# Both ends of attention, and the order of VectorE's maxima and subtractions, in a fused tokenise-attend-route kernel

## The chip, the cores and the metric

The kernel runs on one core of one Trainium2 chip. The metric is the device time of one execution in microseconds. The core has five engines with their own instruction queues: TensorE (PE, with its weight loads as PEld), VectorE (DVE), ScalarE (ACT), GpSimd (POOL) and SyncE (SP, which only issues DMAs here). They meet through semaphores: an instruction waits until a counter has reached a value that another engine's finished instruction brings it to.

## The reference, cut to what matters

```
z = layernorm(patches(x))                       # 16 images, 36 patches each
z = layernorm(z @ W_proj + b_proj)
h = concat([cls, z] + pos_emb, txt)             # 16 images x 114 tokens x 256
n = layernorm(h); q, k, v = split(n @ w_attn.T) # 16 heads of 16
p = softmax(causal(q @ k.T * 16 ** -0.5))
h = h + (p @ v) @ w_proj.T
n = layernorm(h); probs = softmax(n @ gate_w)   # 8 experts
e = argmax(probs); w = probs[e]                 # one expert per token
h = h + w * (gelu(n @ w1[e] + b1[e]) @ w2[e] + b2[e])
```

## The kernel before

Three stages follow one another. **Tokeniser.** The patches are normalised, transposed and multiplied as six tiles (`patch_mm(0)` to `patch_mm(5)`); VectorE adds the bias, normalises (`tile_stats`) and adds the positions (`tile_rows`), and SyncE copies each finished tile into the rows of the images. TensorE also transposes the attention weights (`weight_T`) and the experts' bias `b1` (L903), and ScalarE copies these out of PSUM (L658, L664).

**Attention.** `attention(s, par)` exists once for each engine, and step s works on several images at once: scores and softmax of image f = s, the projections q, k, v of image n = s + 1, the transposed input of image s + 2, the output projection and residual of image b = s - 1, and the router's logits of image r = s - 2. Steps 0 to 3 and 12 to 16 are written out, and the steps between stand in a loop of two. The order on every engine is that of the code; nothing reorders it. The 16 heads of an image form four groups g of four heads, one PSUM bank each (banks 2 to 5). A causal mask is written into each bank first (TensorE's `mask`, ScalarE's `write_mask`), and the scores are added to it (L1018).

VectorE then finds the row maxima of each group (`largest`, L1512) and subtracts them for groups 1 to 3 (`subtract_largest`, L1519); the subtraction must see its own maximum finished, for which it waits on a semaphore. ScalarE exponentiates: group 0 straight from PSUM in four instructions with the negated maximum as bias (`exponentiate_scores`, L747), groups 1 to 3 in one instruction each (`exponentiate`, L753). TensorE transposes the probabilities (`probs_T`, L993). ScalarE copies groups 0, 1 and 3 out (`copy_pT`, L738) and VectorE group 2 (L1601). When all four are copied TensorE forms the row sums (L1075) and the products with v (L1082); VectorE takes the reciprocal of the sums (L1529). `project_qk` is L920, `project_v` L926, `norm_T` L912, the output projection L1037.

At three late steps VectorE has routing work besides: at step 14 (`choosing`) it picks the experts of images 0 to 12, at step 15 (`routing`, which is also the step with the last image's softmax) it computes the slots of their tokens and tags them for TensorE, whose matmuls (`tell`) turn them into row numbers, and at step 16 (`ending`) it reads these numbers (`read_tokens`, L1457 to L1463), after which GpSimd gathers the tokens of a block of 128 from DRAM (`load_block`, L576). Before the tell TensorE runs ten idle matmuls (`keep_awake(10, A)`, L836). VectorE's queue at the end of step 15 also holds the second layernorm of image 14: statistics (L1583, L1594), then the scaling (`ln2_norm`, L1496), between which GpSimd raises the variance to the power -1/2 (L521).

**Experts.** 22 blocks of 128 slots, each with one expert. Per block TensorE transposes the gathered tokens (`block_T`, L1096), multiplies by w1 (`hidden`, L1111, two halves of 16 matmuls) and by w2 (`down`, L1124). Blocks 0, 1 and 21 use w2 whole (`down_whole`, L1138); for the others ScalarE and VectorE split the activations and w2 into an upper and a lower part (`upper_w2` L792, `split_act` L1650 and L1652, `lower_w2` L1658) for three faster matmuls each. VectorE copies the transposed block (`copy_block`, L1636) and finishes it (`finish_block`, L1668 and L1673, which counts `blk_done`). A gather of block k waits for `blk_done` to reach k - 3. Blocks 4 to 19 are turns of a loop. While blocks 0 to 3 run, so does the second part of the routing: a `tell` of the remaining tokens (L1171) and one of the weights (L1184), each behind a tag on VectorE (L1452). Both ScalarE and TensorE stand in fixed order as well.

## Time and profile before

| | us |
|---|---|
| three runs | 364.02, 364.49, 365.88 |
| median | 364.49 |
| the profiled execution | 365.54 |
| its span, first to last instruction | 363.8 |
| PE busy | 338.1 (93%) |
| PEld busy | 299.7 (82%) |
| DVE busy | 286.6 (79%) |
| ACT busy | 212.2 (58%) |
| POOL busy | 108.1 (30%) |

The tokeniser takes the first 38 us of the span, the attention steps go from there to about 200, and the blocks fill the rest. The busy share of PE is high in all of them, so the idle stretches, the stretches with a low granted clock, and what ended each wait are what to look for.

### The profile page before, as it was taken

Reading aid. Unit: us, or ns where it says so; the run is one execution under the profiler, and the core shown is the slowest. Engines: PE = TensorE matmul, PEld = TensorE weight load, DVE = VectorE, ACT = ScalarE, POOL = GpSimd, SP = SyncE. Lnnn points to the kernel's source line nnn. Section 1 sums busy time; section 2 is a strip of 40 time slices with the busy share of each in tenths; the row PEclk is TensorE's granted clock in tenths of the full one; section 3 lists DMA queues with packets and bytes.
Section 4 is the critical chain, followed back from the end, with each engine's and each line's share of the span. In section 5 each row is a group of like instructions: output and inputs, shape, how many; then the busy total and the mean of one; then the engine's idle time right before and its main releaser. Section 6 shows DMA issues by size and latency. Waiting matters only on the chain.

```text
span 363.8 us, 9763 instructions
## 1 busy us (share of the span) xinstructions
PE 338.1 (93%) x3329; PEld 299.7 (82%) x3329; DVE 286.6 (79%) x583; ACT 212.2 (58%) x533; POOL 108.1 (30%) x192
## 2 busy tenths in 40 slices
PE   4799999999999999999978999799999999999991
PEld 2477777888888888888855989799999999999991
DVE  1886879999898989988997466868878878877870
ACT  1553377777676777777752455447657656566540
POOL 5452522222222222220003213205233234243231
PEclk9999999999999999999998999999999999999998
DMA  7462089910000000000018796727466575562000
GB/s 191 155 220 87 25 271 349 328 57 28 28 26 26 23 25 18 25 26 29 13 35 308 264 388 199 269 87 245 161 242 220 169 254 199 183 245 85 30 2 0
DMA packets 24350, 50.35 MB, mean 138 GB/s; under 512 B 2130, under 2 KB 14587, under 8 KB 24195
## 3 DMA queue, kind: packets, MB, share of 16 engines
q1 hardware_dynamic: 20699, 41.56, 34.3%
q0 software_dynamic: 2816, 7.64, 6.3%
q10 hardware_dynamic: 808, 0.79, 0.7%
q8 instruction: 16, 0.26, 0.3%
q14 instruction: 11, 0.09, 0.1%
HBM read 43.78 MB, written 6.62 MB: 139 GB/s over the span
## 4 chain that ended last, share of the span: by engine, by line
PE 78%; DVE 7%; DMA 4%; ACT 4%; issue 3%; POOL 1%; DVEq 0%; SPq 0%; POOLq 0%; ACTq 0%
PE bank L1111 18%; PE bank L1124 14%; PE bank L920 7%; PE bank L993 6%; PE bank L857 4%; PE bank L1018 4%; PE bank L1075 4%; PE bank L926 3%; PE bank L1082 3%; PE bank L1037 3%; DMA rows_room<-token_rows,from_row 2%; DMA experts<-in_x_dram 2%; ACT w_ring L738 2%; PE bank L1138 2%; PE bank L1096 1%
## 5 line engine op out<-in xcount | busy, mean ns | idle before, releaser
L1111 PE MATMUL bank<-blkT,w_ring 128*128 128x128 f32 x704 | 82.7, 275 | 0.0
L1111 PEld LDWEIGHTS bank<-blkT,w_ring 128*128 128x128 f32 x704 | 80.7, 192 | 0.1
L792 ACT ACTIVATE w_up<-experts 128x1024 fp32r x38 | 38.1, 1053 | 40.2 <-PE bank L1124 40.2
L802 ACT ACTIVATE rows_room<-bank,b1T 128x128 f32<-128x128 f32 x176 | 49.7, 365 | 15.3 <-PE bank L1111 14.7
L576 POOL DMA_INDIRECT rows_room<-token_rows,from_row x22 | 22.9, 1040 | 97.9 <-DVE blk_out L1673 92.3
L1124 PE MATMUL bank<-w_up,act_up 128*128 128x256 f32 x152 | 45.2, 298 | 1.9 <-DVE w_low L1658 1.9
L1658 DVE TENSOR_TENSOR w_low<-experts,w_up 128x1024 fp32r<-128x1024 f32 x38 | 44.7, 1217 | 0.0
L1124 PE MATMUL bank<-w_up,act_low 128*128 128x256 f32 x152 | 43.7, 287 | 0.0
L1124 PE MATMUL bank<-w_low,act_up 128*128 128x256 f32 x152 | 43.4, 286 | 0.0
L1512 DVE TENSOR_REDUCE smax<-bank 114x4 f32<-114x456 f32 x64 | 38.5, 624 | 2.5 <-PE bank L1018 0.9
L519 POOL TENSOR_TENSOR rs<-mv,eps 114x1 f32<-114x1 f32 (+1 forms) x31 | 6.0, 195 | 109.7 <-DVE mv L1594 89.6
L993 PE MATMUL bank<-ident,w_ring 114*114 114x114 f32 x256 | 32.1, 266 | 1.6 <-ACT w_ring L753 1.5
L753 ACT ACTIVATE w_ring<-w_ring 114x456 f32<-114x456 f32 x48 | 27.7, 580 | 8.6 <-DVE w_ring L1519 8.2
L1529 DVE RECIPROCAL work<-bank 128x228 f32<-128x228 f32 x16 | 25.3, 1581 | 8.6 <-PE bank L1075 8.6
L584 POOL DMA_INDIRECT out_dram<-blk_out,to_row x22 | 26.3, 1194 | 18.3 <-DVE blk_out L1673 12.8
L993 PEld LDWEIGHTS bank<-ident,w_ring 114*114 114x114 f32 x256 | 27.1, 138 | 5.3 <-ACT w_ring L753 2.7
L920 PE MATMUL bank<-work,attn_w 128*128 128x114 f32 x256 | 31.4, 276 | 0.0
L1124 PEld LDWEIGHTS bank<-w_up,act_up 128*128 128x128 f32 x152 | 29.4, 193 | 2.1 <-issue 2.1
L1650 DVE CAST act_up<-rows_room 128x1024 fp32r<-128x1024 f32 x19 | 13.6, 715 | 21.8 <-PE bank L1124 20.7
L920 PEld LDWEIGHTS bank<-work,attn_w 128*128 128x128 f32 x256 | 29.9, 192 | 0.7 <-ACT work L677 0.4
L1124 PEld LDWEIGHTS bank<-w_low,act_up 128*128 128x128 f32 x152 | 29.5, 194 | 0.0
L1124 PEld LDWEIGHTS bank<-w_up,act_low 128*128 128x128 f32 x152 | 29.3, 193 | 0.0
(182 smaller groups left out, 637.1 us busy)
## 6 DMA issues: line engine op xcount, KB each, us to landing
w_ring<-in_L_ffn_w_dram SPq DMA_DIRECT2D x22, 1024.0 KB, 5.2
experts<-in_L_ffn_w_dram SPq DMA_DIRECT2D x8, 1024.0 KB, 12.6
token_rows<-work SPq DMA_DIRECT2D x16, 228.0 KB
experts<-in_x_dram SPq DMA_DIRECT2D x3, 576.0 KB, 6.7
rows_room<-in_txt_dram SPq DMA_DIRECT2D x1, 1232.0 KB
attn_w<-in_L_ffn_b_dram SPq DMA_DIRECT2D x1, 1024.0 KB, 9.4
experts<-in_L_tok_W_proj_dram ACTq DMA_DIRECT2D x2, 384.0 KB, 5.7
experts<-in_L_attn_w_attn_dram SPq DMA_DIRECT2D x1, 768.0 KB, 4.8
```

What stands on the lines that cost most here:

```text
L576: pool.indirect_dma_start(out=blk_in[:, k % RING, :], out_offset=None, in_=token_rows[0:known * T, :], in_offset=bass.IndirectOffsetOnAxis ...
L584: pool.indirect_dma_start(out=out_rows, out_offset=bass.IndirectOffsetOnAxis(ap=to_row[:, k:k + 1].bitcast(U32), axis=0), in_=blk_out[:, k ...
L753: act.activation(probs[:, g, :, :], probs[:, g, :, :], ACT.Exp).then_inc(exp_done, 1)
L792: act.activation(w2_up[:, part, :], w2_sb[:, bass.ds(e, 1), part, :], ACT.Copy)\
L802: ins = act.activation(actT[:, par, c, :], bank[2 * par + c // 4][:, c % 4 * 128:(c % 4 + 1) * 128], ACT.Gelu, bias=b1T[:, bass.ds(e * FC ...
L920: ins = pe.matmul(A[:, m * T:(m + 1) * T], w_attnT[:, k, m * 128:(m + 1) * 128], xnT[:, par, k, :], start=(k == 0), stop=(k == EC - 1))
L993: ins = pe.matmul(bank[2 + g][0:T, i * T:(i + 1) * T], probs[:, g, i, :], ident[0:T, 0:T], start=(i == 0), stop=(i == HG - 1), is_transpos ...
L1111: ins = pe.matmul(bank[2 * par + n][:, j * 128:(j + 1) * 128], w1_now[:, slot, c, f * 128:(f + 1) * 128], blkT[:, par, c, :], start=(c == ...
L1124: ins = pe.matmul(bank[4 + par][:, 0:E], a[:, c, :], w[:, c, :], start=(c == 0 and n == 0), stop=(c == FC - 1 and n == 2))
L1512: dve.tensor_reduce(smax[:, g, :], bank[2 + g][0:T, 0:HG * T].rearrange("p (h t) -> p h t", h=HG), AX.X, ALU.max, negate=(g == 0)).then_in ...
L1529: dve.reciprocal(rsum, OX[:, EC * T:2 * EC * T]).then_inc(rsum_done, 1)
L1658: dve.tensor_tensor(w2_low[:, part, :], w2_sb[:, bass.ds(e, 1), part, :], w2_up[:, part, :].bitcast(F32), ALU.subtract).then_inc(w2_split, 1)
```

## The change

1. **Start.** TensorE runs the first half of `patch_mm(5)` directly after the last weight transposes, then `norm_T(0, 0)`, the other half, `project_qk(0, 0)`, three masks, `norm_T(1, 1)`, the `b1` transpose and the last mask. Before, the order was: `b1` transpose, `patch_mm(5)`, `norm_T(0, 0)`, three masks, `project_qk(0, 0)`, last mask, `norm_T(1, 1)`. ScalarE's copy of `b1` moves behind its copy of the second transposed input. VectorE's `tile_rows(5)` moves into step 0, behind the second maximum.
2. **Every step but the last softmax.** VectorE's order of largest(2), subtract(1), largest(3), subtract(2), subtract(3) becomes largest(2), subtract(1), subtract(2), largest(3), subtract(3).
3. **Last softmax (step 15).** VectorE subtracts nothing: all four maxima are negated and ScalarE exponentiates each group with four instructions from PSUM, between its copies. VectorE's routing work up to the tag now stands ahead of the residual's statistics. `keep_awake(10, A)` becomes `keep_awake(5, A)`.
4. **First blocks.** TensorE puts the first half of `hidden(2)` ahead of the tell of the late tokens. VectorE runs the weights' sums and tag before `copy_block(4, 0)`, and `split_act(3, 1)` and `lower_w2(3)` ahead of the late row numbers and of `finish_block(2)`.

```diff
             for g in range(4):
                 keep_wT(g)
-            act.wait_ge(wT_ps, 5)
-            act.activation(b1T[:, :], bank[6][:, 0:X * FC], ACT.Copy).then_inc(wT_copied, 1)
...
             copy_xnT(1, 1)
+            act.wait_ge(wT_ps, 5)
+            act.activation(b1T[:, :], bank[6][:, 0:X * FC], ACT.Copy).then_inc(wT_copied, 1)
             copy_v(0, 0)
...
-                if f is not None:
-                    exponentiate_scores()
-                    if n is not None:
-                        copy_q(n)
+                if f is not None and n is None:
+                    exponentiate_scores(0)
+                    exponentiate_scores(1)
+                    copy_pT(0)
+                    exponentiate_scores(2)
+                    copy_pT(1)
+                    exponentiate_scores(3)
+                    copy_pT(2, pT2_copied)
+                    copy_pT(3)
+                elif f is not None:
+                    exponentiate_scores(0)
+                    copy_q(n)
                     exponentiate(1)
                     exponentiate(2)
                     copy_pT(0)
                     exponentiate(3)
                     copy_pT(1)
-                    if n is None:
-                        copy_pT(2, pT2_copied)
                     copy_pT(3)
...
             weight_T(3)
-            pe.wait_ge(wT_copied, 3)
-            pe.wait_ge(ld_const, 32)
-            pe.transpose(bank[6][:, 0:X * FC], b1_nat[:, :], ident[0:X * FC, 0:X * FC]).then_inc(wT_ps, 1)
-            patch_mm(5)
-            pe.wait_ge(wT_copied, 5)
+            patch_mm(5, range(0, PC // 2))
...
             norm_T(0, 0)
+            patch_mm(5, range(PC // 2, PC))
+            pe.wait_ge(wT_copied, 4)
+            project_qk(0, 0)
             for g in range(NG - 1):
                 if g == 2:
                     pe.wait_ge(pz_biased, TILES - 1)
                 mask(g)
-            project_qk(0, 0)
+            norm_T(1, 1)
+            pe.wait_ge(ld_const, 32)
+            pe.transpose(bank[6][:, 0:X * FC], b1_nat[:, :], ident[0:X * FC, 0:X * FC]).then_inc(wT_ps, 1)
             pe.wait_ge(pz_biased, TILES)
             mask(NG - 1)
-            norm_T(1, 1)
...
-                        keep_awake(10, A)
+                        keep_awake(5, A)
...
             down_whole(0, 0, e, 1)
+            hidden(2, 2, [0])
             pe.wait_ge(tokens_tagged, 2)
             tell(OX[:, TELLS:TELLS + 2 * LATE], tagged2, B, 0, 2).then_inc(tokens_ps, 1)
-            hidden(2, 2)
+            hidden(2, 2, [1])
...
             tile_stats(TILES - 1)
-            tile_rows(TILES - 1)
...
                         largest(1)
+                        tile_rows(TILES - 1)
                     if routing:
                         compare_counts()
-                    largest(2)
-                    if routing:
+                        largest(2)
                         sum_full()
-                    subtract_largest(1)
-                    if routing:
                         end_full()
-                    largest(3)
-                    if routing:
+                        largest(3)
                         cap_full()
-                    subtract_largest(2)
-                    if routing:
                         compare_blocks(EARLY, early_end[0:1, 1:])
                         early_slots()
-                    subtract_largest(3)
-                    if routing:
                         count_ends(EARLY)
                         find_left_over()
                         keep_experts(0, EARLY)
+                    else:
+                        largest(2)
+                        subtract_largest(1)
+                        subtract_largest(2)
+                        largest(3)
+                        subtract_largest(3)
...
+                    if routing:
+                        keep_logits(r)
+                        own_slots(FIRST)
+                        sum_slots(FIRST)
+                        whole_slots(FIRST)
+                        part_slots(FIRST)
+                        cast_slots(FIRST)
+                        find_blocks(in_blk1, FIRST, 0, EARLY)
+                        find_slots(0, FIRST)
+                        tag(tagged1, in_blk1, 0, 2).then_inc(tokens_tagged, 1)
                     dve.wait_ge(resid_done, b + 1)
                     dve.bn_stats(six2[:, 1 - par, :], res).then_inc(ln2_chain, 1)
...
-            copy_block(4, 0)
             dve.wait_ge(l_exp, 2)
             sum_exps(second_part)
...
             tag(tagged2, in_blk2, 2, 2 + PIECES).then_inc(weights_tagged, 1)
+            copy_block(4, 0)
+            split_act(3, 1)
+            for half in range(2):
+                lower_w2(3, half, expert_of((0, 3), first))
...
             finish_block(2, 2, expert_of((0, 2), first))
-            split_act(3, 1)
-            for half in range(2):
-                lower_w2(3, half, expert_of((0, 3), first))
```

## Rows read from the trace of the kernel before

**Rows 1.** The page: chain that ended last, its shares by engine.
```profile
PE 78%; DVE 7%; DMA 4%; ACT 4%; issue 3%; POOL 1%; DVEq 0%; SPq 0%; POOLq 0%; ACTq 0%
```

**Rows 2.** Stretches: length, busy us by engine (instructions), PE's granted clock, DMA share, GB/s.
```profile
190.40:193.60 3.20, 3.20 (x25) 1.91 (x27) 2.47 (x5) 0.00 (x0) 0.00 (x0) 0.50 0.91 329
234.70:238.00 3.30, 3.30 (x18) 3.30 (x17) 0.88 (x3) 0.00 (x0) 0.00 (x0) 0.50 0.69 277
```

**Rows 3.** Waits, 70 to 180 us: total us, times, longest.
```profile
PEld bank L1075 <- ACT w_ring L738: 4.6, 8, 0.6
...
PEld bank L1075 <- DVE w_ring L1601: 2.2, 4, 0.7
```

**Rows 4.** Timeline of one loop step: start, us, engine, line, operation [idle before].
```profile
120.41 1.16 DVE L1519 TENSOR_TENSOR w_ring<-bank,smax 114x456 f32<-114x456 f32 x2
121.49 0.41 DVE L1575 TENSOR_TENSOR work<-bank,rows_room 114x256 f32<-114x256 f32 x1
121.93 0.43 DVE L1583 BATCH_NORM_STATS2 six<-work 114x6 f32<-114x256 f32 x1
...
123.01 0.62 DVE L1601 COPY w_ring<-bank 114x456 f32<-114x456 f32 x1
...
123.25 0.55 ACT L738 ACTIVATE w_ring<-bank 114x456 f32<-114x456 f32 x1 [0.26 <-PE bank L993]
```

**Rows 5.** Timeline, start of attention.
```profile
35.04 2.83 PE L857 MATMUL bank<-experts 128*96 128x256 f32 x12
...
36.06 0.42 DVE L1302 TENSOR_SCALAR work<-rows_room,mv,rs 114x256 f32<-114x256 f32 x1 [0.42 <-POOL rs L521]
...
38.60 2.04 PE L920 MATMUL bank<-work,attn_w 128*128 128x114 f32 x16
...
40.94 0.79 ACT L694 ACTIVATE work<-bank,in_pair 128x228 f32<-128x228 f32 x2
```

**Rows 6.** Timeline, ScalarE in step 1.
```profile
56.24 0.53 ACT L738 ACTIVATE w_ring<-bank 114x456 f32<-114x456 f32 x1
...
56.67 0.57 ACT L753 ACTIVATE w_ring<-w_ring 114x456 f32<-114x456 f32 x1
```

**Rows 7.** Timeline, last softmax to first gather.
```profile
184.00 1.10 ACT L747 ACTIVATE w_ring<-bank,smax 114x114 f32<-114x114 f32 x4
...
189.14 0.17 DVE L1594 BATCH_NORM_AGGREGATE mv<-six 114x2 f32<-114x6 f32 x1
...
189.66 0.55 POOL L521 TENSOR_TENSOR rs<-rs,minus_half 114x1 f32<-114x1 f32 x1
...
189.67 3.41 PE L836 MATMUL bank<-mask_bf,ident_bf 114*114 114x456 bf16 x10 [0.76 <-ACT w_ring L738]
...
192.13 0.26 DVE L1452 TENSOR_TENSOR tag_room<-in_blk,tags 114x104 bf16<-114x104 bf16 x1
...
193.45 0.16 DVE L1457 COPY token_of<-bank 128x4 f32<-128x4 f32 x1 [0.73 <-PE bank L958]
...
194.99 1.23 POOL L576 DMA_INDIRECT rows_room<-token_rows,from_row  x1 [4.78 <-DVE from_row L1463]
```

**Rows 8.** Timeline, first blocks.
```profile
213.35 0.57 PE L958 MATMUL bank<-tag_room,in_slot 114*128 114x36 bf16 x16 [0.56 <-DVE tag_room L1452]
...
228.05 2.00 ACT L792 ACTIVATE w_up<-experts 128x1024 fp32r x2 [1.95 <-PE bank L1124]
...
230.80 0.68 DVE L1650 CAST act_up<-rows_room 128x1024 fp32r<-128x1024 f32 x1
...
232.66 2.37 DVE L1658 TENSOR_TENSOR w_low<-experts,w_up 128x1024 fp32r<-128x1024 f32 x2
...
234.04 0.36 PE L1124 MATMUL bank<-w_up,act_up 128*128 128x256 f32 x1 [1.89 <-DVE w_low L1658]
```

**Rows 9.** Timeline, one gather and its block's transposes in the loop.
```profile
264.50 0.97 POOL L576 DMA_INDIRECT rows_room<-token_rows,from_row  x1 [4.16 <-DVE blk_out L1673]
...
268.93 0.20 PEld L1096 LDWEIGHTS bank<-ident,rows_room 128*128 128x128 f32 x2 [0.22 <-DMA rows_room<-token_rows,from_row]
```

25 lines of the change are left out of this document (8 added, 17 removed).

## The prediction

> **What bounds the kernel now.** I read the page's chain first: it lies on TensorE for most of its length [rows 1]. Work hidden beside TensorE is worth nothing, and a gain has to close a gap on PE or shorten work on it. The second view is the table of stretches. The granted clock is 0.50 in two of them, the 1.2 GHz level instead of 2.4: one starts while TensorE runs its idle matmuls after the last softmax, the other just after it has stood idle 1.89 us for the split w2 [rows 2, 7, 8].
>
> The third view is the waits of the attention loop. There PE's only repeated gap is before the row sums, and it is put down to ScalarE's last copy 8 times and to VectorE's copy 4 times [rows 3]. The step itself shows how near these are: ScalarE's copy starts after a short wait for PE's last transposes and ends at 123.80, VectorE's ends at 123.63 [rows 4]. So ScalarE's copy is last, it waits for PE itself, and VectorE has 0.17 us to spare. In the loop of the blocks PE is without gaps, apart from small waits for a gather [rows 9].
>
> **Part 1, start: -0.5 us, and -0.25 in step 1.** The twelve recorded instructions of the last patch product take 2.83 us, of which 2.45 lie before the next instruction can start, and they, the `b1` transpose and three masks all stand ahead of the first projection, at 38.60 [rows 5]. In the new order the first half starts at about 34.5, where the wait for ScalarE's third weight copy and the `b1` transpose stood (0.5 us), and ends at 35.75. The first normalised input is ready at 36.48 [rows 5], so PE stands for 0.8 us, transposes it until 36.85, does the other half until 38.07 and starts the projection there: 0.53 us earlier. The masks (0.2 us each) and the second transpose then run while ScalarE copies q and k, which took 0.36 us and 0.79 [rows 5]; the scores start after those copies, so they keep the 0.53. VectorE's `tile_rows` (0.48 us) now stands in step 0 behind the second maximum, but ScalarE's second exponential there waits for the next image's q, so the extra 0.4 us is covered; without that cover it would cost 0.4. SyncE's last tile copy and the w2 loads behind it start about 1 us later; step 3 and the first blocks read them tens of microseconds afterwards.
>
> In step 1 the third exponential stands behind a copy and starts at 56.67 [rows 6]. With subtract(2) one place (0.54 us) earlier, the exponential of group 2 and the copy move up and the limit is subtract(3), ready at 56.36: about 0.25 us won.
>
> **Part 2, every other step: 0.** Independent neighbours on VectorE start 0.54 us apart although each takes 0.62: two subtractions take 1.16. A dependent neighbour starts 0.03 us after the end of the first, as the statistics at 121.93 after the residual that ends at 121.90 [rows 4]. So subtract(3) directly behind its own maximum starts 0.65 us after it instead of 0.54, and all that follows on VectorE comes 0.11 us later. The slack is 0.17, so this is free in the loop. Nothing is won either: ScalarE gets its exponentials up to 0.5 us sooner, but its last copy waits for PE's transposes, which run back to back. Bounds: 0 and 12 x 0.11 = 1.3 us lost. I take 0, and 0.1 lost in step 14, where the choosing of experts uses up the slack.
>
> The Trainium skill, "VectorE: DVE Perf Modes", section "The DRAIN you can't avoid", has it that a semaphore between chained VectorE instructions costs nothing extra. By that rule the 0.1 of step 14 would be nil too; the rows here differ (0.54 against 0.65), and I go by them.
>
> **Part 3, last softmax to the first gather: -0.7 us.** VectorE drops three subtractions (3 x 0.54 = 1.6) and moves the statistics behind the tag (0.43). Six small instructions that used to be separated by long ones now follow their own input directly, at 0.05 to 0.1 each, 0.45 in all. Thus the tag, at 192.13 [rows 7], starts near 190.55. But the layernorm of image 14 now stands between the tag and the reading of the row numbers: statistics 0.46, then from the aggregation to the end of GpSimd's power 1.07 (189.14 to 190.21 [rows 7]), then the scaling 0.41. It ends near 192.75, and this is late next. On ScalarE three exponentials of 0.58 become twelve instructions; four take 1.10, and start 0.25 apart [rows 7], so a group costs 1.0. From 184.00, with four groups and four copies of 0.45 interleaved and a wait for each transpose, it ends near 190.2, where PE could go on at 189.67 before [rows 7], about 0.6 us later. Five idle matmuls then take 1.0 us at the high clock and 1.9 at the low one (ten took 3.41 [rows 7]), so the tell ends at 191.8 or 192.8. Either way VectorE reads at about 192.7, against 193.45 [rows 7]. GpSimd's gather follows 1.5 us later as before, and the first block with it: -0.7. Bounds: -0.3 (if the stretch of low clock and a longer ScalarE chain add up) and -0.85 (by the layernorm alone).
>
> The skill's page "ScalarE: Activation LUTs", section "What ACT_TABLE_LOAD costs", gives an ACTIVATE with a pointer bias about 280 ns plus 0.833 ns per element, overlapping its neighbour by 93: an estimate of 0.28 us between starts, which speaks against this part. It would make ScalarE 0.4 us later again; the layernorm on VectorE would still hide it at the high clock.
>
> **Part 4, first blocks: -0.7, -2.0 and -1.65 us.** PE waits 0.56 us for the tag of the late tokens, its weight loader more [rows 8]. The first half of `hidden(2)` has its inputs and fills that: -0.7, the matmul before it having ended earlier than its record. The tell is then 1.1 us later, and so is `blk_done` for block 0 and the gather of block 4, whose use lies two block stages further on; a gather and the wait for it take 4.4 us [rows 9].
>
> The big term is block 3. PE stands 1.89 us at 234.04 for w2's lower part [rows 8]. VectorE's `split_act(3)` starts at 230.80, while what releases it, the end of `down(2)`, came just before 228.05: ScalarE's own split starts at 228.05 on the same event [rows 8]. Between stood the block copy, the weights' sums and tag, the row numbers and a finish. In the new order sums and tag run before `down(2)` ends, so the split starts 2.8 us sooner. That is more than the wait, and 2.0 us with the wake-up go. Behind it the clock was 0.50 for 3.3 us [rows 2]. Without the idle I expect no fall, and work done at half speed there costs half: 1.65 us.
>
> Given back: `finish_block(2)` now stands behind the split and ends near 233.1 on the old clock less 0.7, so the gather of block 6 is issued at 233.4 and used at 237.8, a distance of 4.4. In the loop it is 4.43 with a wait of 0.22 at its end [rows 9]. I charge 0.2 us; the bound is 0 to 0.7.
>
> **Sum.** -0.53 - 0.25 + 0.1 - 0.7 - 0.7 - 2.0 - 1.65 + 0.2 = -5.5 us. Against the profiled execution (365.54, span 363.8) that is 360.0. The median of the runs is 1.05 lower, so the forecast is 364.49 - 5.5 = 359.0.
>
> **The rivals.**
> *The clock stays as it was (0.13).* The gap at block 3 closes but the slow stretch comes anyway, at block 3 or in a neighbouring one, since something other than this idle sets it. For it: the other slow stretch follows a time in which PE was partly busy. Against: the fall comes 0.7 us after the wait. Time 359.0 + 1.65 = 360.7.
> *VectorE becomes the bound of the loop (0.12).* If the slack of 0.17 isn't there, as in the 4 of 12 steps put down to VectorE [rows 3], twelve steps lose up to 0.11 each: 360.3. With the loss of more of part 3: 361.
> *One end brings nothing (0.10).* If the gather of block 6 lands late and each later one with it, or VectorE isn't at `split_act(3)` in time, the gain of part 4 is halved: 361 to 362.5.
> *Slower (0.05).* The wait of subtract(3) for its own maximum costs far more than 0.03 us. Every step has it, and beyond the slack it goes straight to the row sums. To cancel 5.5 us and add 1.8 it must cost 7.3 / 14 = 0.52 us per step beyond the slack, so the subtraction would start over 0.6 us after the maximum's end: 366.5. For it only that no row shows this pair without something between; against it the 0.03 of rows 4.
>
> **How the numbers follow.** The forecast has 0.60 (358.0 to 360.0 by the bounds of parts 1 to 4). The range takes in the clock rival and the loop rival and part of the third: 357.6 to 361.8. Under 0.5%, 1.8 us, a measurement can't tell a change. Faster by more: 0.60 + 0.13 + 0.12 + 0.04 = 0.89. Within it 0.06, slower 0.05.
>
> **What would show it.** In the changed kernel's trace: `project_qk` starts half a microsecond earlier; steps in the loop keep their 9.35 us; subtract(3) starts 0.65 us after largest(3) does; the tag before the first gather comes 1.6 us earlier from the start of the step, the gather only 0.7; PE has no wait on L1658 at block 3 and the clock column reads 1.00 there; the gather of block 6 ends within 0.7 us of its use. A loop step of 9.45 us or more, or a second row at 0.50 near block 3, makes the prediction wrong.

## The result and the profile after

The changed kernel takes 362.1 us (median of 6 runs, 361.43 to 362.93) where the kernel before took 366.13 (median of 6, 364.02 to 367.33): a ratio of 0.9888, 95% interval 0.9858 to 0.9917. Forecast were 5.5 us of gain and 359.0 us, with a range of 357.6 to 361.8: the median lies 0.3 above it. The forecast had started from 364.49, the median of three runs; the median of six is 1.6 us higher, more than the 0.3 by which the range was missed. The measured gain is the better test: 4.0 us by the medians, and 3.6 in the profiled execution, which took 361.9 us with a span of 360.1, against 365.54 and 363.8.

The start of the first row sums of each step (L1075 before, L1082 after) and of the block stages cuts the span into pieces that can be set side by side. They add up to it. The "register loop" is the loop of two steps whose counter is in a register; the other steps are written out.

| piece, us | forecast | before | after | change |
|---|---|---|---|---|
| start to the row sums of step 0 | -0.53 | 49.33 | 48.96 | -0.37 |
| step 1 | -0.25 | 9.26 | 9.02 | -0.24 |
| step 3 | 0 | 9.25 | 9.99 | **+0.74** |
| eight steps of the register loop | 0 | 75.01 | 76.07 | **+1.06** |
| steps 2, 12 and 13 | 0 | 27.77 | 27.64 | -0.13 |
| step 14 | +0.1 | 9.26 | 9.33 | +0.07 |
| row sums of step 14 to the first `hidden` | -0.7 | 20.77 | 20.96 | **+0.19** |
| first `hidden` to `hidden(2)` | -0.7 | 13.12 | 11.99 | -1.13 |
| `hidden(2)` to `hidden(5)` | -3.45 | 24.72 | 21.51 | -3.21 |
| all later blocks | 0 | 125.28 | 124.67 | -0.61 |

Three rows went wrong, all the other way. Three more need a word before they are read:

- The start depends on when the first normalised input is ready, and in this execution that was 0.23 us later (36.29 against 36.06). From that input to the row sums of step 0 it is 13.26 us before and 12.68 after, 0.58 less, and the other profiled runs repeat both numbers to 0.05 (the first experiment, with VectorE's old order, has 12.93).
- `hidden(2)` now starts ahead of the tell, so the tell's 0.4 us went from the piece "first `hidden` to `hidden(2)`" to the next one. Without that shift the two changes are -0.7 and -3.6.
- The loop of blocks in this execution had one wait for a gather left, 0.2 us long. From `hidden(5)` to `hidden(20)` it took 100.51 us, with 101.13 before; a second run of the same kernel has 100.83, and the other kernels 100.49 to 101.19. So part of the -0.61 is a matter of the run.

The page's chain of the changed kernel, to be set against [rows 1]. TensorE's share fell, VectorE and SyncE's queue came in:
```profile
PE 62%; DVE 15%; SPq 6%; DMA 6%; issue 6%; ACT 3%; DVEq 1%; POOL 0%; ACTq 0%
```

Two stretches of the changed kernel, columns as in [rows 2]: the first begins where the first stretch at 0.50 began before, but is twice as long; the second begins with `down(3)`, behind which the second stretch at 0.50 stood before, and it is gone.
```profile
190.00:196.80 6.80, 5.90 (x62) 3.96 (x66) 4.23 (x10) 1.15 (x3) 1.60 (x3) 0.50 0.88 327
232.50:236.50 4.00, 4.00 (x36) 4.00 (x36) 3.03 (x10) 1.60 (x5) 1.55 (x2) 1.00 0.80 259
```

The waits from 70 to 180 us, as in [rows 3] (total, times, longest). Before, the loader waited 4.6 us for ScalarE and 2.2 for VectorE; now it is 5.9 and 2.3, PE's own wait, which was for ScalarE before (1.8 us, 9 times), is now for VectorE, and a new row is last: VectorE waits for the stored rows, once.
```profile
PEld bank L1082 <- ACT w_ring L738: 5.9, 8, 0.8
...
PE bank L1082 <- DVE w_ring L1615: 3.5, 8, 0.9
PEld bank L1082 <- DVE w_ring L1615: 2.3, 3, 1.3
...
DVE work L1581 <- DMA token_rows<-work: 0.8, 1, 0.8
```

One loop step of the changed kernel, as in [rows 4], with the weight load that ends it. The third subtraction is now in the pair at 119.96; the fourth starts 0.66 after its own maximum, as forecast. VectorE's copy ends at 124.40 and ScalarE's at 124.39, and yet the load starts only at 124.72.
```profile
119.96 1.16 DVE L1526 TENSOR_TENSOR w_ring<-bank,smax 114x456 f32<-114x456 f32 x2
121.04 0.62 DVE L1519 TENSOR_REDUCE smax<-bank 114x4 f32<-114x456 f32 x1
121.70 0.63 DVE L1526 TENSOR_TENSOR w_ring<-bank,smax 114x456 f32<-114x456 f32 x1
...
123.78 0.62 DVE L1615 COPY w_ring<-bank 114x456 f32<-114x456 f32 x1
123.84 0.55 ACT L738 ACTIVATE w_ring<-bank 114x456 f32<-114x456 f32 x1 [0.23 <-PE bank L999]
124.72 0.57 PEld L1082 LDWEIGHTS bank<-w_ring,ones_pair 114*32 114x32 f32 x16 [0.75 <-ACT w_ring L738]
```

The start, as in [rows 5]: the two halves of the last patch product with the transposes between them, and the projection at 38.31 instead of 38.60.
```profile
34.65 1.46 PE L863 MATMUL bank<-experts 128*96 128x256 f32 x6
...
36.76 0.42 PE L914 MATMUL bank<-ident,work 114*128 114x114 f32 x2 [0.65 <-DVE work L1310]
...
37.01 1.46 PE L863 MATMUL bank<-experts 128*96 128x256 f32 x6
...
38.31 1.94 PE L922 MATMUL bank<-work,attn_w 128*128 128x114 f32 x16
```

SyncE's issues in the changed kernel (start, time in the queue): the last copies of tiles, the eight w2 loads, and behind them the first stores of normalised rows.
```profile
29.98 15.70 SPq L427 DMA_DIRECT2D rows_room<-experts  x10
47.34 18.84 SPq L440 DMA_DIRECT2D experts<-in_L_ffn_w_dram  x8
66.22 2.40 SPq L446 DMA_DIRECT2D token_rows<-work  x2
```
The same three before. The tile copies began 0.2 us sooner and ended 1.5 us sooner, and the loads and the stores behind them began 1.4 and 1.3 us sooner:
```profile
29.75 14.43 SPq L427 DMA_DIRECT2D rows_room<-experts  x10
45.90 18.96 SPq L440 DMA_DIRECT2D experts<-in_L_ffn_w_dram  x8
64.90 3.68 SPq L446 DMA_DIRECT2D token_rows<-work  x2
```
This is what the new wait row is: in step 3 VectorE may not overwrite `work` before the store that reads it is done.
```profile
75.08 0.42 DVE L1581 TENSOR_TENSOR work<-bank,rows_room 114x256 f32<-114x256 f32 x1 [0.82 <-DMA token_rows<-work]
```

The last softmax of the changed kernel, as in [rows 7]: TensorE stands for 0.82 before group 3's transposes (and for 0.85 before group 2's at 188.79; before the change these two waits were 0.30 and 0.62). ScalarE's last copy ends at 191.81, five idle matmuls take 2.12 us and the sixteen row sums 1.75, which take 0.98 in every other step.
```profile
190.22 1.01 PE L999 MATMUL bank<-ident,w_ring 114*114 114x114 f32 x4 [0.82 <-ACT w_ring L747]
191.26 0.55 ACT L738 ACTIVATE w_ring<-bank 114x456 f32<-114x456 f32 x1 [0.66 <-PE bank L999]
191.85 0.26 DVE L1459 TENSOR_TENSOR tag_room<-in_blk,tags 114x104 bf16<-114x104 bf16 x1
191.91 2.12 PE L842 MATMUL bank<-mask_bf,ident_bf 114*114 114x456 bf16 x5 [0.69 <-issue]
...
194.29 1.75 PE L1082 MATMUL bank<-w_ring,ones_pair 114*32 114x228 f32 x16
194.40 0.16 DVE L1464 COPY token_of<-bank 128x4 f32<-128x4 f32 x1 [0.38 <-PE bank L960]
...
195.94 1.23 POOL L576 DMA_INDIRECT rows_room<-token_rows,from_row  x1 [2.37 <-DVE from_row L1470]
```

Block 3, as in [rows 8]: VectorE's split starts with ScalarE's, w2's lower part with it 2.2 us sooner, and `down(3)` at 232.50 without a wait. The gather of block 6 is issued at 234.64 and used at 238.93, also without one.
```profile
228.62 0.69 DVE L1656 CAST act_up<-rows_room 128x1024 fp32r<-128x1024 f32 x1 [1.08 <-PE bank L1131]
228.65 2.00 ACT L798 ACTIVATE w_up<-experts 128x1024 fp32r x2 [1.95 <-PE bank L1131]
...
230.49 2.35 DVE L1664 TENSOR_TENSOR w_low<-experts,w_up 128x1024 fp32r<-128x1024 f32 x2
...
232.50 0.37 PE L1131 MATMUL bank<-w_up,act_up 128*128 128x256 f32 x1
...
234.64 0.97 POOL L576 DMA_INDIRECT rows_room<-token_rows,from_row  x1 [6.70 <-DVE blk_out L1679]
...
238.93 0.25 PEld L1103 LDWEIGHTS bank<-ident,rows_room 128*128 128x128 f32 x2
```

### The profile page after: what moved, and what is told of

The parts are those of the page before. It is cut to its first block, busy times and chain, and to the rows that moved or that the text cites. A ratio compares the mean times of both kernels' runs of the same rounds, so it can differ in the third digit from the quotient of the medians.

```text
span 360.1 us, 9762 instructions
## 1 busy us (share of the span) xinstructions
PE 335.0 (93%) x3324; PEld 298.3 (83%) x3324; DVE 286.6 (80%) x580; ACT 217.3 (60%) x542; POOL 109.8 (30%) x192
## 4 chain that ended last, share of the span: by engine, by line
PE 62%; DVE 15%; SPq 6%; DMA 6%; issue 6%; ACT 3%; DVEq 1%; POOL 0%; ACTq 0%
PE bank L1118 22%; PE bank L1131 15%; SPq L440 5%; DVE smax L1519 4%; PE bank L1082 3%; PE bank L1024 3%; PE bank L1145 3%; PE bank L863 3%; DMA token_rows<-work 2%; PE bank L1089 2%; DMA experts<-in_x_dram 2%; PE bank L922 2%; DVE w_ring L1526 2%; PE bank L999 2%; DVE w_ring L1615 2%
## 5 line engine op out<-in xcount | busy, mean ns | idle before, releaser
L1131 PE MATMUL bank<-w_low,act_up 128*128 128x256 f32 x152 | 42.6, 280 | 0.0
L584 POOL DMA_INDIRECT out_dram<-blk_out,to_row x22 | 27.9, 1270 | 18.3 <-DVE blk_out L1679 12.8
L738 ACT ACTIVATE w_ring<-bank 114x456 f32<-114x456 f32 x49 | 27.0, 551 | 6.5 <-PE bank L999 4.3
L1131 PEld LDWEIGHTS bank<-w_up,act_up 128*128 128x128 f32 x152 | 28.6, 188 | 0.0
L1131 PEld LDWEIGHTS bank<-w_up,act_low 128*128 128x128 f32 x152 | 28.5, 187 | 0.0
```

The source lines that it names most:

```text
L584: pool.indirect_dma_start(out=out_rows, out_offset=bass.IndirectOffsetOnAxis(ap=to_row[:, k:k + 1].bitcast(U32), axis=0), in_=blk_out[:, k ...
L738: act.activation(probsT[:, g, :, :, :], bank[2 + g][0:T, 0:HG * T].rearrange("p (c v t) -> p c v t", c=EC, v=2), ACT.Copy).then_inc(copied, 1)
L1131: ins = pe.matmul(bank[4 + par][:, 0:E], a[:, c, :], w[:, c, :], start=(c == 0 and n == 0), stop=(c == FC - 1 and n == 2))
```

## Experiments

All ratios are to the kernel before, timed beside each group of runs on the same chip; its medians there were 365.6, 366.4 and 365.6 us. The changed kernel's ratio was 0.9888 (0.9858 to 0.9917). The intervals of the runs with a single cure overlap with it, so what an edit is worth is read from the pieces of the profiled execution and not from the time. Only the last kernel is faster than the changed one in the time itself.

### The loop: whose copy is late, and where the wait stands

First the order of maxima and subtractions alone was put back in the changed kernel.
```diff
                         largest(2)
                         subtract_largest(1)
-                        subtract_largest(2)
                         largest(3)
+                        subtract_largest(2)
                         subtract_largest(3)
```


> The changed kernel with the old order of maxima and subtractions (largest 2, subtract 1, largest 3, subtract 2, subtract 3) in all steps but the last. Theory A: in the eight steps of the loop VectorE's copy of group 2 is what the row sums wait for, 0.35 us after its end, so the 0.11 us that the new order adds is paid in full. Undone, a loop step takes 9.38 us on average instead of 9.51, 1.06 us less over the loop; steps 2, 12 and 13 lose 0.05 each and step 1 loses 0.24, so the span falls by about 0.7. Rival B: the loop steps are longer for another reason (the DMAs of the w2 loads, or ScalarE): the loop stays at 9.51 and the span rises by 0.2 to 0.4, the loss of step 1.

361.27 us, ratio 0.9857 (0.9803 to 0.9911). The eight loop steps take 75.07 us instead of 76.07, steps 12 and 13 9.26 and 9.27 instead of 9.21, step 1 9.26 again instead of 9.02. So the order costs 0.13 us a step in the loop and gives 0.05 in a written-out step and 0.24 in step 1. Step 3 took 9.51 instead of 9.99: with the old order VectorE comes later to the wait that is the subject of the next section, and waits 0.47 us instead of 0.82. The span is 360.0 and not 0.7 less, since in this run the first normalised input came 0.4 us later and the later blocks took 0.7 more. The opposite test, the order alone in the kernel before:
```diff
-                    largest(3)
...
                     subtract_largest(2)
+                    if not routing:
+                        largest(3)
```

> The kernel before with VectorE's third subtraction ahead of the fourth group's maximum and nothing else. From the comparison of the two traces: step 1 shorter by 0.24, written-out steps 9.21 instead of 9.26, the eight loop steps 76.07 instead of 75.01, step 14 9.33: net +0.7 us of span, 364.5. What the prediction had: loop steps unchanged, step 1 shorter by 0.25, step 14 0.1 longer: -0.15 us net.

365.68 us, ratio 1.0025 (0.999 to 1.0061). Steps 1 to 3 are 9.02, 9.22, 9.21, the loop 76.05, step 14 9.33: each of these pieces as in the changed kernel. The span of 363.9 lies 0.6 under the expected one because a stretch at 0.50 is missing among the blocks, which is taken up with part 4 below. Order and loop step belong together in both kernels.

Why VectorE is late in the loop although its copy ends no later than ScalarE's can be read from the register and semaphore records on TensorE, which the timeline view leaves out. In the loop step above, VectorE's copy ends at 124.40; TensorE's queue then does one register instruction of L1007 (124.44) and two waits that have long been met, L1072 (124.54) and L1073 (124.64), and loads weights at 124.72. The wait for VectorE's copy is the first of a row, and about 0.1 us per entry stand behind it. All eight steps of the loop show it: the load comes 0.31 or 0.32 us after the end of VectorE's copy, whatever ScalarE's does. In the written-out steps there is no register instruction, and the load follows VectorE's copy by as little as 0.05 (step 3). In the kernel before the loop looked the same: the copy ends at 123.63 [rows 4], the register instruction starts at 123.67, the load at 123.95. The Trainium skill, "Perfetto Trace Analysis", section "Identifying Dependency Chains", says that semaphore instructions may be inserted ahead of one that waits on several engines; the trace agrees, with 0.1 us for each here.

So the two waits were moved to the end of the row, in all steps.
```diff
-                    probs_copied(2)
-                    probs_copied(3)
                     if b is not None:
                         pe.wait_ge(resid_done, b + 1)
...
                     pe.wait_ge(v_copied, f + 1)
+                    probs_copied(2)
+                    probs_copied(3)
```


> The changed kernel, with TensorE's two waits for the last probability copies (groups 2 and 3) moved behind its other waits ahead of the row sums, so that these are the last thing its queue does before the first weight load. Theory A (in the register loop the queue still works through its other waits after VectorE's copy of group 2 has landed, 0.35 us against 0.06 to 0.10 in the written-out steps, and that is what made VectorE late by 0.11 per step): the loop step falls from 9.51 to 9.21..9.30 us, the eight loop steps from 76.07 to 73.7..74.5, the time by 1.5 to 2.3 us. Rival B (the 0.35 us is the wait's own latency in a loop, whatever its place): loop steps stay at 9.51, time unchanged. Step 3 keeps its 9.99 in both.

361.2 us, 0.9872 (0.9826 to 0.9917). The loop gave 75.32, 0.75 us less, not the 1.6 to 2.4 expected, and written-out steps lost: 9.27 instead of 9.21, step 1 9.20, step 14 9.53. The load now follows VectorE's copy by 0.22 to 0.28 in every step from step 1 on. The register instruction still comes behind that copy (124.70, copy end 124.55), and in written-out steps the waits are no longer in the order that gave 0.05. The second try touched the loop alone and put the fourth group's wait, which needs the register instruction, ahead of the third's.
```diff
+                    if isinstance(s, int):
                         probs_copied(2)
                         probs_copied(3)
...
                     pe.wait_ge(v_copied, f + 1)
+                    if not isinstance(s, int):
+                        probs_copied(3)
+                        probs_copied(2)
```


> The changed kernel with TensorE's two waits for the last probability copies moved behind its other waits in the register loop alone, the fourth group's ahead of the third's, so that the register work of the fourth group's wait no longer stands behind VectorE's copy; the written-out steps keep their order. Theory A (the loop step is long because after VectorE's copy TensorE's queue still does one register instruction and two waits, some 0.1 us each: 124.44, 124.54, 124.64, weight load at 124.72): the row sums start 0.07 to 0.15 after VectorE's copy instead of 0.35, the loop step 9.26 to 9.32, the eight steps 74.1 to 74.6 instead of 76.07, steps 12 and 13 keep 9.21. Rival B (something else keeps 0.25, as when both waits stood last in every step): 75.3 as there.

The eight loop steps take 74.47 us (9.31 each), steps 12 and 13 9.22 and 9.21. In the loop step the register instruction is at 123.32, ahead of the end of the copy at 123.85; behind the copy stands one wait (123.89), and the load comes at 123.97, 0.12 after it.
```profile
123.23 0.62 DVE L1619 COPY w_ring<-bank 114x456 f32<-114x456 f32 x1
123.28 0.55 ACT L738 ACTIVATE w_ring<-bank 114x456 f32<-114x456 f32 x1 [0.23 <-PE bank L999]
123.97 0.57 PEld L1086 LDWEIGHTS bank<-w_ring,ones_pair 114*32 114x32 f32 x16 [0.55 <-ACT w_ring L738]
```
That is 1.6 us won by moving two waits, and it shows the mechanism. The kernel's time, 361.12 us (0.9886, 0.984 to 0.9932), doesn't show it: in the profiled run (361.89, span 360.0) the clock was at 0.50 for 10.2 us from 190.0, and the last softmax took 21.97 us instead of 20.96.

### Step 3: the store behind the loads

`tile_rows(5)`, and with it SyncE's last tile copy, was put back where it stood before.
```diff
             tile_stats(TILES - 1)
+            tile_rows(TILES - 1)
...
                         largest(1)
-                        tile_rows(TILES - 1)
```

> The changed kernel with the last tile's tile_rows back ahead of attention. Theory A: moved into step 0, it holds SyncE's last tile copy and with it the eight w2 loads and the first store of normalised rows behind them; VectorE's residual in step 3 waits for that store (0.82 us idle). Undone, the w2 loads start 1.4 us earlier, the wait is gone, step 3 takes 9.25 us instead of 9.99, and the span falls by 0.7, less up to 0.2 if the scores' maxima then start later. Rival B: the store is late because DMA traffic differs from run to run: the wait stays or goes without regard to the edit, and the span moves by less than 0.3 otherwise.

361.36 us, 0.9869 (0.9812 to 0.9925), span 359.5. The first store is issued at 65.0, and step 3 takes 9.21. So it is this edit of part 1, which the prediction let pass. It brought nothing either: from the first normalised input to the row sums of step 0 it is 12.66 us without it and 12.68 with it. A cure that keeps the edit: the last three w2 loads between the first stores.
```diff
-            for e in range(X):
+            for e in range(X - 3):
                 load_w2(e)
...
-            loop_by(2, sp, B - 2, keep)
+            keep(0, 0)
+            load_w2(X - 3)
+            keep(1, 1)
+            load_w2(X - 2)
+            keep(2, 0)
+            load_w2(X - 1)
...
```


> The changed kernel with the last three of SyncE's eight w2 loads moved between its first stores of normalised rows, so that the first store is issued after five loads instead of eight. Theory A (in step 3 VectorE waits 0.82 us for the store of step 0, which SyncE issues only behind all eight loads, at 66.2): the first store is issued 6 to 7 us sooner, the wait goes, step 3 falls from 9.99 to 9.21, time by 0.75. Rival B (a later load of w2 is itself late for the first blocks, or the store is slowed by loads that share the queues): step 3 9.21 but a new wait on w2 at the first block, or step 3 unchanged.

361.23 us, 0.9867 (0.9822 to 0.9912), span 359.3. Step 3 takes 9.21, VectorE has no wait for the store, and no other piece moved by more than 0.15 us. SyncE's queue in this kernel shows what the loads cost: five take 8.57 us to issue, of the 18.84 for all eight in the changed kernel.
```profile
47.21 8.57 SPq L440 DMA_DIRECT2D experts<-in_L_ffn_w_dram  x5
58.58 0.32 SPq L449 DMA_DIRECT2D token_rows<-work  x1
```

### The last softmax: no gain, or a gain that the clock took

The changed kernel with the last softmax, the tag and the ten idle matmuls of the kernel before:
```diff
-                if f is not None and n is None:
-                    exponentiate_scores(0)
-                    exponentiate_scores(1)
...
-                        keep_awake(5, A)
+                        keep_awake(10, A)
...
-                        tag(tagged1, in_blk1, 0, 2).then_inc(tokens_tagged, 1)
                     dve.wait_ge(resid_done, b + 1)
```

> The changed kernel with its third part undone: the last softmax with VectorE's three subtractions and ScalarE's single exponentials, the routing work behind the statistics, ten idle matmuls. Theory A: the part was worth nothing, since ScalarE's longer chain leaves PE idler, the clock then stays at 0.50 for 6.8 us instead of 3.4, and the low clock eats the earlier tag. Undone: one stretch of 3.4 us at 0.50, first scores of step 15 to first hidden matmul 19.1 us instead of 19.3, span -0.2 (between -0.5 and +0.2). Rival B: the part did win its 0.7 us and the loss came from elsewhere: the stretch takes 19.9 and the span rises by 0.7.

From the row sums of step 14 to the first `hidden` this took 20.94 us, as long as with the new softmax (20.96), with one stretch of 3.4 us at 0.50, as theory A had it; the span was 360.6, and the 0.5 us more lie in the block loop. Its times scattered (363.62, 362.38 to 368.47 over 10 runs; 0.9954, 0.9917 to 0.9991), and so did this piece in other kernels with the old softmax: 20.77, 20.94, 21.80 (the order alone) and 21.92 (part 4 alone, below). Its median time is 1.5 us above the changed kernel's, but part 4 alone, with the same old softmax, is 0.6 us below it. A run-to-run matter hides terms of this size. The old softmax with the new place of the tag was slower still:
```diff
-                    exponentiate_scores(1)
-                    copy_pT(0)
-                    exponentiate_scores(2)
...
+                        subtract_largest(1)
...
+                        subtract_largest(2)
...
+                        subtract_largest(3)
```

> The changed kernel with the old last softmax (maxima and three subtractions on VectorE, three wide exponentials on ScalarE), but the tag and the halved idle matmuls where the change put them. If the twelve narrow exponentials are what ended ScalarE's chain 1.1 us late and let the clock fall for 6.8 us: the transposes of group 3 about 1 us sooner after the row sums of step 14, no or one 3.4 us stretch, and from there to the first hidden matmul 20.3 to 20.7 against 20.96. If VectorE's chain of tag, layernorm and row numbers sets the gather either way, its three subtractions make it 1 us later and it is 21.2 or more.

363.56 us, 0.9945 (0.992 to 0.9969), the piece 21.63: with the three subtractions on VectorE ahead of it the layernorm ends 14.24 us after the row sums of step 14 instead of 13.01, and the gather starts at 15.69 instead of 14.93. The clock did not fall near 190 there, but for 6.8 us from 198.7.

The traces suggest another cause. The fall of the clock at 190.0 comes while TensorE waits for ScalarE between the transposes. So idle matmuls were put there.
```diff
                     probs_T(1)
+                    if n is None:
+                        pe.wait_ge(ranks_kept, 2)
+                        keep_awake(4, A)
                     probs_T(2)
+                    if n is None:
+                        keep_awake(4, A)
                     probs_T(3)
```


> The changed kernel with four idle matmuls put before each of the third and fourth groups' transposes of the last softmax, where TensorE stood 0.8 to 1.0 us waiting for ScalarE. Theory A (the stretch at 0.50 from 190.0 that lasts 6.8 us comes from these idle times): the stretch is gone or halved to 3.4 us, the row sums to the tell come 0.9 to 1.5 us sooner on TensorE, and from the row sums of step 14 to the first hidden matmul 20.96 becomes 20.3 to 20.6 (VectorE's chain of statistics stays, and limits it). Rival B (the clock falls there all the same): 20.96 stays within 0.2. Rival C: the idle matmuls delay the transposes, 21.2 or more.

361.47 us, 0.9882 (0.9847 to 0.9917); in the profiled run the piece takes 20.09 us and the granted clock doesn't fall there. The time itself shows no gain, and the mean granted clock of the twelve timed runs tells why the cure isn't certain: it was 0.993 to 0.996 in eight of them, but 0.979 to 0.989 in four, and in the changed kernel's six runs 0.982 to 0.989. To tell the code from the run, the changed kernel, this one, and the old softmax with the same idle matmuls were each profiled in one more run (the third is the edit of the first run of this section with the diff above).

> The changed kernel once more, for one look. If the 6.8 us at 0.50 from 190.0 belong to the code of the last softmax, they are there again, at 189.5 to 190.5, and the row sums of step 14 to the first hidden matmul take 20.9 to 21.0. If they are a matter of the run, the length or the place differs, and the stretch with them.

> The changed kernel with four idle matmuls ahead of each of the third and fourth groups' transposes, once more. Theory A (TensorE's idle before these transposes makes the clock fall): no stretch at 0.50 before 195, 20.0 to 20.2 us again. Rival (its full clock was a matter of the run): a stretch of 3.4 or 6.8 us near 190, 20.7 to 21.0.

> The changed kernel with the last softmax, tag and ten idle matmuls of the kernel before, and the same four idle matmuls ahead of the third and fourth groups' transposes. This gives the worth of the new softmax at the high clock: if the prediction's -0.7 for it was right and only the clock hid it, 20.7 to 20.9 here against 20.1 with the new one. If the idle matmuls alone brought the 0.87, 20.0 to 20.2 here too.

| piece, us | no idle matmuls added | added |
|---|---|---|
| new softmax | 20.96, 20.74 (6.8 us at 0.50 both times) | 20.09, 19.77 (none at 0.50) |
| old softmax | 20.77, 20.94 (3.4 us at 0.50) | 20.85 (none at 0.50) |

The other kernels here that have the new softmax without these matmuls show the stretch from about 190 too: 6.8 us long in three (20.67, 20.86 and 20.96 us) and 10.2 in one (21.97). A fifth, with the waits last, stood just as idle between the transposes (1.01 and 0.82 us), and its clock fell only at 192.7, for 3.4 us (19.87). The old softmax had 3.4 us in three runs and 6.8 in one (the order alone, 21.80).

The repeat of the changed kernel has its slow stretch again, over 6.8 us from 190.4; the kernel with the idle matmuls has none. First the one, then the other:
```profile
190.40:197.20 6.80, 6.11 (x70) 3.79 (x68) 4.43 (x9) 0.66 (x2) 2.00 (x4) 0.50 0.82 328
```
```profile
190.00:196.80 6.80, 4.63 (x75) 3.11 (x74) 5.63 (x13) 1.49 (x5) 1.98 (x3) 1.00 0.89 324
```
The second one's timeline shows the prediction's part 3 at the high clock. The transposes no longer wait, ScalarE's last copy ends at 191.49 (10.4 us after the row sums of step 14, 0.6 later than before), the five matmuls take 1.14, and the gather starts 14.44 us after those row sums, against 15.11 before: 0.67 earlier.
```profile
189.32 0.93 PE L842 MATMUL bank<-mask_bf,ident_bf 114*114 114x456 bf16 x4
...
190.31 0.60 PE L999 MATMUL bank<-ident,w_ring 114*114 114x114 f32 x4
190.94 0.55 ACT L738 ACTIVATE w_ring<-bank 114x456 f32<-114x456 f32 x1 [0.25 <-PE bank L999]
191.59 1.14 PE L842 MATMUL bank<-mask_bf,ident_bf 114*114 114x456 bf16 x5 [0.69 <-issue]
...
195.54 1.24 POOL L576 DMA_INDIRECT rows_room<-token_rows,from_row  x1 [1.89 <-DMA token_rows<-work]
```
With the old softmax at the same clock TensorE waits for the tag, which is where VectorE's three subtractions show:
```profile
193.64 0.48 PE L954 MATMUL bank<-tag_room,in_slot 114*128 114x8 bf16 x13 [0.50 <-DVE tag_room L1458]
...
195.70 1.23 POOL L576 DMA_INDIRECT rows_room<-token_rows,from_row  x1 [4.30 <-DVE from_row L1469]
```
At the high clock the piece is 0.8 to 1.1 us shorter with the new softmax (19.77 and 20.09 against 20.85; the last is a single run). But only 0.2 us of that is the gather's earlier start. With the old softmax it starts 14.68 us after the row sums of step 14 when the clock is high, and 14.62 in the run of part 4 alone, whose last softmax is the same code and whose clock fell only at 201.3; the 15.11 of the kernel before holds 0.4 us of its low clock. The rest lies behind the start: the gathered rows land 3.6 and 4.3 us after it with the new softmax, and 4.8 with the old (4.1 to 5.8 in the five other runs with the old one, 3.6 to 3.8 in the others with the new one). Why they land sooner wasn't tested. The loads of w1 that are in flight with them are issued 1.2 us sooner in the new order.

What the low clock costs the new softmax is 0.65 to 1.2 us of the piece (20.74 and 20.96 against 20.09 and 19.77). The old one's 3.4 us at 0.50 made its gather 0.4 us later, but its piece not longer (20.77 against 20.85), since the rows landed sooner in that run.

### Part 4 alone, and the cures together

The kernel before with the edits of part 4 only:
```diff
+            hidden(2, 2, [0])
             pe.wait_ge(tokens_tagged, 2)
...
-            hidden(2, 2)
+            hidden(2, 2, [1])
...
-            copy_block(4, 0)
...
             tag(tagged2, in_blk2, 2, 2 + PIECES).then_inc(weights_tagged, 1)
+            copy_block(4, 0)
+            split_act(3, 1)
...
             finish_block(2, 2, expert_of((0, 2), first))
-            split_act(3, 1)
```

> The kernel before with the fourth part alone (half of hidden(2) ahead of the tell; the split of block 3 ahead of the row numbers and the finish). Theory A: the whole net gain is here: no wait before the late tell (-0.7), none at block 3 (-2.1), no stretch at 0.50 behind it (-1.5) and fewer waits for gathers in the loop of blocks (0 to -0.6): span 359.2 (358.8 to 359.6), 4.3 to 4.9 us less, below the changed kernel's 360.1. Rival B: part of that gain came from blocks that start at another phase against the DMAs and the clock's stretches: the low stretch stays (+1.6) and the span is 360.5 or more.

361.52 us, 0.9867 (0.9814 to 0.992): the whole measured gain of the change, from one of its parts. The profiled run was its slowest, 363.68 with a span of 361.9 where 359.2 was expected. The first gather, issued at 194.71, was used at 200.51 after a wait of 2.0 us on TensorE, so the last-softmax piece reads 21.92, and 3.4 us at 0.50 from 201.3 lengthened the first blocks (13.27). `hidden(2)` to `hidden(5)` took 21.52, as in the changed kernel.

That piece says more beside the run of the order alone, whose blocks are those of the kernel before. TensorE waits 1.88 us at block 3 there, as it did before, but the clock stays at 1.00 behind it, and the piece takes 23.21 us instead of 24.72. First the wait, then the stretch behind it:
```profile
235.93 0.36 PE L1124 MATMUL bank<-w_up,act_up 128*128 128x256 f32 x1 [1.88 <-DVE w_low L1659]
```
```profile
236.50:240.00 3.50, 3.50 (x33) 3.50 (x32) 1.79 (x5) 0.83 (x1) 0.00 (x0) 1.00 0.68 266
```
So the same idle was followed by a low clock in one of two profiled runs, and 1.5 us of the difference between the profiled executions of the two kernels is that stretch. Of 23 timed runs of the kernel before, three have a mean clock of 0.996 or 0.997, which leaves some 3 us or less at 0.50 in the whole span. The stretch at the very end of the span is 2.8 us long in the profiled run, so these three had none at block 3 either. None of the 15 profiled runs with part 4 has a stretch there. Whether filling the idle keeps the clock up isn't shown.

The three cures (the diffs of the waits in all steps, of the w2 loads and of the idle matmuls):

> The three edits of the runs beside it together. If they are independent, span 360.1 - 1.9 - 0.4 - 0.75 = 357.0, the time about 3 us below that of the changed kernel. Rival: once TensorE no longer waits at step 3 and in the loop, another wait (the transfer of token rows, ScalarE's copies) takes up part of it: 358 to 359.

360.35 us, 0.9858 (0.981 to 0.9905), span 358.0 and not 357.0: the waits-last edit brought 0.76 in the loop and took back 0.2 in step 14 and as much in step 1. With the loop-only waits in its stead, and VectorE's old order in the loop alone:
```diff
                         subtract_largest(1)
+                        if isinstance(s, int):
                             subtract_largest(2)
                         largest(3)
+                        if not isinstance(s, int):
+                            subtract_largest(2)
                         subtract_largest(3)
```


> The changed kernel with the loop waits of the run beside it, VectorE's old order of maxima and subtractions in the register loop alone, the last three w2 loads between the first stores, and the idle matmuls in the last softmax. Expected: loop steps 9.25 to 9.28 (eight: 74.0 to 74.3), step 3 9.21, last row sums to first hidden matmul 20.1; span 360.1 - 1.9 - 0.75 - 0.85 = 356.6, time 358.4. Rival: the old order saves nothing once the queue is out of the way, since ScalarE bounds the step; then as beside it, 9.26 to 9.32.

358.67 us (358.4 to 359.36, 5 runs), ratio 0.9809 (0.9775 to 0.9844), span 356.6: the time is 3.4 us and the span 3.5 us under the changed kernel's, and the intervals of the two ratios don't meet. Loop 74.15, step 3 9.22, step 1 9.02, last softmax 20.12. In its loop step ScalarE's copy, not VectorE's, is last: VectorE's ends at 122.45, ScalarE's at 122.61, the load is at 122.66.
```profile
121.83 0.62 DVE L1639 COPY w_ring<-bank 114x456 f32<-114x456 f32 x1
122.06 0.55 ACT L750 ACTIVATE w_ring<-bank 114x456 f32<-114x456 f32 x1 [0.25 <-PE bank L1011]
122.66 0.55 PEld L1103 LDWEIGHTS bank<-w_ring,ones_pair 114*32 114x32 f32 x16 [0.47 <-ACT w_ring L750]
```

## Why the prediction was wrong, step by step

**Part 4 was right in its waits; its clock term was partly luck.** The sum had -4.15 us for it and its two pieces gave -4.34. The wait for the late tag gave 0.7 (0.7 forecast) and the wait at block 3 gave 2.1 (2.0). `split_act(3)` starts with ScalarE's split as worked out, and the gather of block 6, issued 4.3 us ahead of its use, made no wait at all (0.2 charged). The term for the clock, -1.65, came out as -1.5 between the two profiled executions, and the clock read 1.00 as forecast. But it took the idle for the cause of the fall, and in the run of the order alone the same idle of 1.88 us brought none. In a part of its runs the kernel before had nothing to give back there.

**Part 1 was right at its first step.** -0.53 forecast, -0.37 measured in a run whose first input came 0.23 us late, and -0.58 from that input on; with VectorE's old order 0.25 of this is missing, so the start needed part 2 as well. TensorE stood 0.65 us for the normalised input, 0.8 was forecast. Step 1 gave -0.24 of -0.25, and its cause is VectorE's order (it goes with that order alone, and comes with it alone).

**The step that failed first: "VectorE has 0.17 us to spare", hence "free in the loop".** The 0.11 by which the order makes VectorE later was right (0.66 against 0.54 between starts is 0.12). The slack was read by comparing when the two copies end. What counts is when each reaches the weight load, and TensorE's queue had 0.32 us of entries behind VectorE's signal and less behind ScalarE's: before, the load came at 123.95, 0.32 after the end of VectorE's copy and 0.15 after ScalarE's [rows 4]; these differ by the very 0.17. VectorE was already last in the loop. The term that was put at 0 cost 1.06 us over eight steps (0.13 each): a loop step takes 9.51 us on average, where the prediction named 9.45 or more as the sign that it is wrong, and 9.38 before (it wrote 9.35). The loop rival had this effect and nearly this size (1.3 us over twelve steps); its chance of 0.12 was far too low, and the 4 of 12 waits put down to VectorE [rows 3] were the hint. That the written-out steps differ was seen by neither: there ScalarE was last, and they won 0.05 each.

**The second: "step 3 and the first blocks read them tens of microseconds afterwards".** The loads of w2 are indeed read late. But behind them in SyncE's queue stand the stores of normalised rows, and one of those frees the buffer that VectorE writes in step 3. The 1.3 us by which the queue was later cost 0.74, and the move of `tile_rows(5)` that caused it won nothing.

**The third: -0.7 for part 3.** It measured +0.19. VectorE's side came nearly as worked out: counted from the row sums of step 14 the tag starts 1.4 us sooner (1.6 forecast). But the gather starts only 0.2 sooner, and the first `hidden` comes later. The prediction let the low clock cost 0.9 us on five matmuls and called -0.3 its worst bound. It had not counted that TensorE's idle between the transposes would grow to 0.85 and 0.82 us, nor that the slow stretch would last on over the tell, the row sums (1.75 instead of 0.98) and the products, so that TensorE came to the first block 0.7 us after its rows had landed. The size of 0.7 is found at the high clock (piece -0.8 to -1.1 with the idle matmuls), its mechanism only in part: the gather starts 0.2 us sooner there than with the old softmax at the same clock, and the rest is that its rows land sooner, which the prediction didn't have. The Trainium skill, "TensorE: Matmul & The Clock Gate", section "A second HAM failure mode: psum-queue depth-cycling", tells of another kernel in which short idles between groups of matmuls make the clock go back and forth; the runs here agree in the main (0.50 in 190.40 to 197.20 without the idle matmuls, 1.00 in 190.00 to 196.80 with them), but not in each (the waits-last run, and the four timed runs with a low mean clock).

Together these are 0.74 + 1.06 + 0.89 = 2.7 us lost. The sum's other terms and the block loop, in part by luck, gave 0.8 us more than forecast, which makes 1.9, the distance between the 5.53 of the sum and the 3.64 of the profiled runs. A slip without weight: the slowest rival's 366.5 should read 359.0 + 7.3 = 366.3.

## What to carry to other kernels

Slack between two engines that signal a third is measured at the third's first instruction, not at the ends of the two: count the queue's entries (waits, register instructions) behind each signal, and put the latest signal's wait last. When an edit delays a queue, follow every kind of transfer behind it to who waits for its end, the stores as well as the loads. Before taking work off one engine at the cost of short idles on TensorE, look at the granted clock there in more than one run, try filling the idles if it falls, and don't book a stretch of low clock as a gain from a single profile. To compare two versions of one stage, compare them at the same clock.

## What the runs showed of the hardware

- An entry in TensorE's queue (a met wait or a register instruction) takes about 0.1 us from start to start: 124.44, 124.54, 124.64, load at 124.72. The load came 0.32 us after VectorE's copy when a register instruction and two waits stood behind its end, 0.23 with two entries, 0.12 with one and 0.05 with none.
- Moving waits in the source changed the written-out steps too (9.21 to 9.27): of several waits ahead of one instruction, the one that is served last isn't always the last one written. The order has to be read from the trace.
- SyncE spent 18.8 us to issue eight loads of 1 MB one behind the other, and 8.57 for the first five in the kernel that stops there; the three left took 1.37, 0.37 and 1.81 us when they were spread out. So the last three cost some 10 us of its queue, and a store that takes 0.32 us to issue stood behind them. Whether it is room in the queue that they wait for wasn't tried.
- The changed kernel had its stretch at 0.50 near 190 in each of its two profiled runs, 6.8 us long; it was 3.4 us in the kernel before and 10.2 in one variant. With eight idle matmuls in the gaps four of five profiled runs had none, and in the fifth (the best version) 3.4 us came at 195.0.
- An idle of 1.9 us on TensorE at block 3 was followed by 3.4 us at 0.50 in the kernel before and by none in the run of the order alone.
- A gather of 128 rows for the first block landed 3.6 to 5.8 us after it was issued, in kernels whose gather code is the same.
